# Passing over the padding places of two edge orders in the indirect DMAs of a graph network

**Profile.** One profiled execution on the slowest core, in us unless ns is written; L12 is line 12 of the kernel. 1 busy time (PEld: TensorE's weight loads), 2 busy tenths in 40 slices (PEclk: granted clock), 3 DMA queues, 4 the chain that ended last, 5 costly groups with the idle time before them and its releaser, 6 DMA issues. The chain is left out here.

```text
span 8592.6 us, 67264 instructions
## 1 busy us (share of the span) xinstructions
PE 4748.4 (55%) x17004; PEld 2934.9 (34%) x17004; DVE 3569.0 (42%) x9196; ACT 1509.2 (18%) x5199; POOL 5249.3 (61%) x5611
## 2 busy tenths in 40 slices
PE   3202234454447777687555553777777876654444
PEld 1100013343335555543333332222223663333332
DVE  4201013333335555563222224444446875244445
ACT  0000001010013333321000002222223874000000
POOL 5577756666666666622666662666665882466664
PEclk6655557777678888888666666888888998766666
DMA  3001012222235555544333335666666884333333
GB/s 97 2 3 39 15 39 91 90 90 90 92 123 178 177 178 177 171 107 163 92 92 94 92 90 70 187 188 186 186 188 183 269 272 150 115 93 93 92 92 84
DMA packets 422536, 1037.58 MB, mean 121 GB/s; under 512 B 159993, under 2 KB 188189, under 8 KB 415516
## 3 DMA queue, kind: packets, MB, share of 16 engines
q0 software_dynamic: 223616, 552.46, 23.0%
q1 hardware_dynamic: 198556, 480.95, 17.6%
HBM read 716.74 MB, written 316.30 MB: 120 GB/s over the span
## 5 line engine op out<-in xcount | busy, mean ns | idle before, releaser
L932 POOL DMA_INDIRECT rel_rows<-relation_rows,g_rec x1640 | 1560.0, 951 | 1170.9 <-issue 464.5
L944 PE MATMUL rel_sums<-rel_rows,rel_hot 128*128 128x256 f32 x3280 | 1195.8, 506 | 1177.6 <-issue 507.6
L944 PEld LDWEIGHTS rel_sums<-rel_rows,rel_hot 128*128 128x128 f32 x3280 | 784.4, 251 | 1589.5 <-issue 1196.9
L971 DVE TENSOR_TENSOR g_acc<-rel_sums,g_acc 128x256 f32 x1224 | 517.3, 423 | 1539.1 <-DMA first_w<-in_L_gnn_basis 731.6
L1896 POOL DMA_INDIRECT nmax_rows<-messages,g_rec x832 | 786.9, 946 | 563.7 <-issue 241.0
L768 POOL DMA_INDIRECT rows_by_src<-spread_rows,g_rec x832 | 800.9, 963 | 470.6 <-issue 246.2
L834 POOL DMA_INDIRECT both_rows<-batch_normed,g_rec x832 | 789.8, 949 | 455.4 <-issue 224.7
L605 POOL DMA_INDIRECT records_by_dst<-sort_ring_rec,sort_ring_place x784 | 821.4, 1048 | 377.1 <-issue 238.1
L743 PE MATMUL spread_p_r<-g_big,spread_hot_t 128*128 x1664 | 562.6, 497 | 602.8 <-issue 328.6
L1944 DVE TENSOR_TENSOR g_big<-nmax_short,g_big 128x512 f32 x832 | 575.5, 692 | 654.9 <-PE nmax_short L1917 303.2
L1917 PE MATMUL nmax_short<-nmax_rows,g_ident_b 128*128 128x512 bf16 x2496 | 793.5, 433 | 0.0
(11 more groups left out here) (438 smaller groups left out, 5556.0 us busy)
## 6 DMA issues: line engine op xcount, KB each, us to landing
kept_rows<-nmax_rows SPq DMA_DIRECT2D x208, 536.0 KB
g_big<-kept_rows SPq DMA_DIRECT2D x208, 536.0 KB
both_out_rows<-rows_by_src SPq DMA_DIRECT2D x202, 520.0 KB
att_local_row<-local_of_edge SPq DMA_DIRECT2D x52, 512.0 KB
rel_rows<-relation_rows,g_rec POOLq DMA_INDIRECT x1640
relation_rows<-mix_table SPq DMA_DIRECT2D x25, 1024.0 KB
relation_rows<-fin_table SPq DMA_DIRECT2D x25, 1024.0 KB, 3.9
rows_by_src<-spread_rows,g_rec POOLq DMA_INDIRECT x832
```

The source lines that it names most:

```text
L932: pool.indirect_dma_start(rows[:, slot(n).start + q, 0:words], None, table, bass.IndirectOffsetOnAxis(ap=g.numbers[k][:, n * GRP + q, word ...
L944: last = nc.tensor.matmul(sums[:, unit % slots, 0:width], hot[:, j, :], rows[:, j, :], start=of == 0, stop=of == GRAIN[k] - 1)
L971: nc.vector.tensor_tensor(at, sums[:, unit % slots, 0:width], at, ALU.add).then_inc(added, 1)
```

**Timings so far.**

| what | value |
|---|---|
| time, median of 3 runs | 8593.02 us (8591.91 to 8600.35) |
| profiled execution, its time | 8594.4 us |
| profiled execution, its span | 8592.6 us |
| GpSimd busy | 5249.3 us, 61% of the span |
| TensorE matmuls busy | 4748.4 us, 55% |
| VectorE busy | 3569.0 us, 42% |
| ScalarE busy | 1509.2 us, 18% |
| software DMA queue (the indirect DMAs) | 223616 packets, 552.46 MB, 23.0% of the 16 engines' span |
| hardware DMA queue | 198556 packets, 480.95 MB, 17.6% |

**Reference program.**

```python
# layer 0: gated, sums over both directions
a_in  = segment_sum(feat_in[src]  * iw[:, None], dst)
a_out = segment_sum(feat_out[dst] * ow[:, None], src)
# layer 1: by relation
t = einsum('nd,rdo->rno', h, weight);  agg = segment_sum(t[etype, src], dst)
# layer 2: attention, with self loops
alpha = leaky_relu(s_i[dst] + s_j[src], 0.2);  m = segment_max(alpha, dst)
a = exp(alpha - m[dst]);  a = a / segment_sum(a, dst)[dst]
out = segment_sum(xj * a[:, :, None], dst)
# layer 3: by relation, the other direction
out = segment_sum(xt[edge_type, dst], src)
```

**Modification.** A padding place now carries the index 2 ** 20 in the records (for the gathers in words 0 and 1, for the scatter in word 7, and in the rows of order 1 the number in column D + 1). Each indirect DMA of the five passes gets `bounds_check`, the last valid row, with `oob_is_err=False`: an index above it is passed over, and nothing is copied for it. The scatter of the records in the sort stays without one. As a gather leaves the row of such a place as it was, VectorE clears the ring ahead of each gathering pass, and GpSimd waits for the clearing of a slot before it fills it for the first time. The spare columns that took the padding rows of the scatter are no longer addressed.

```diff
--- before.py
+++ after.py
@@ -53,7 +53,7 @@
 RW = 8
 W_ROW = D + 4
 SEG = DH + 3
-TRASHES = 32
+SKIP = 2 ** 20
 SHARE = 2
 ROWC = CHP + 2 * BUCKETS
 FULL_PAIRS = E // (2 * P)
@@ -171,7 +171,6 @@
         running, rest_of = early[0:B32, 2 * EC:3 * EC], early[0:B32, 3 * EC:4 * EC]
         rank, pos = early[:, 4 * EC:5 * EC], early[:, 5 * EC:6 * EC]
         pos_i = early[:, 6 * EC:7 * EC].bitcast(I32)
-        trash = early[:, 7 * EC:7 * EC + CHP].bitcast(I32)
         tile_b = m.sb("tile_b", [P, 2, EC], BF16)
         in_h = (T * D * 2) // EC
         hots_h = g.big[:, 0:T * D].bitcast(BF16)[:, 0:in_h * EC].rearrange("p (b c) -> p b c", c=EC)
@@ -305,11 +304,13 @@
             c.step(nc.vector.memset(hole_row[:], 0.0))
             c.step(nc.vector.memset(empty, 0.0))
             c.wait()
+            nc.vector.memset(hole_row[:, D + 1:D + 2], float(SKIP))
             nc.vector.memset(hole_row[:, D + 2:D + 3], -1.0)
             nc.vector.memset(empty[:, :, 2], -1.0)
-            dve.wait_ge(numbered, 2)
+            nc.vector.memset(empty[:, :, 0:2], float(SKIP))
+            dve.wait_ge(numbered, 1)
             nc.vector.tensor_copy(spare_f[:], spare_i[:])
-            nc.vector.tensor_copy(empty[:, :, 7], trash).then_inc(filled, 1)
+            nc.vector.memset(empty[:, :, 7], float(SKIP)).then_inc(filled, 1)
             nc.vector.memset(zeros[:], 0.0)
             dve.wait_ge(edges_in, 240)
 
@@ -576,9 +577,6 @@
         @block.gpsimd
         def _(pool):
             nc.gpsimd.iota(spare_i[:], [[0, 1]], base=P * (CHP + 2), channel_multiplier=2 * P).then_inc(numbered, 1)
-            nc.gpsimd.iota(early[:, 7 * EC:7 * EC + TRASHES * -(-CHP // TRASHES)].bitcast(I32),
-                           [[0, -(-CHP // TRASHES)], [1, TRASHES]], base=CHP,
-                           channel_multiplier=ROWC).then_inc(numbered, 1)
             nc.gpsimd.memset(row_of[:], 0.0).then_inc(masks, 1)
             nc.gpsimd.memset(pick[:], 0.0).then_inc(masks, 1)
             nc.gpsimd.memset(below[:], 1.0).then_inc(masks, 1)
@@ -766,8 +764,8 @@
                     pool.wait_ge(row_made, n + 4)
                     for q in range(GRP):
                         pool.indirect_dma_start(rows_dram.ap(), bass.IndirectOffsetOnAxis(
-                            ap=g.numbers[0][:, n * GRP + q, 7:8], axis=0), rows[:, slot(r).start + q, :], None
-                            ).then_inc(landed[r % SRING], 16)
+                            ap=g.numbers[0][:, n * GRP + q, 7:8], axis=0), rows[:, slot(r).start + q, :], None,
+                            bounds_check=P * ROWC - 1, oob_is_err=False).then_inc(landed[r % SRING], 16)
 
             in_full(turn_of)
 
@@ -786,6 +784,7 @@
         far = m.sb("far", [P, 2, GRP, P])
         sums = m.ps("sums", [P, 4, 512])
         out_sums = m.ps("out_sums", [P, 4, 512])
+        blank = m.sem("blank")
         ready, hot_ready, far_made, out_hot_ready, summed, out_summed, added, out_added, kept = (
             m.sem(n) for n in ("ready", "hot_ready", "far_made", "out_hot_ready", "summed", "out_summed",
                                "added", "out_added", "kept"))
@@ -830,9 +829,12 @@
             for n in range(GROUPS):
                 if n >= RING:
                     pool.wait_ge(summed, n - RING + 1)
+                else:
+                    pool.wait_ge(blank, n + 1)
                 for q in range(GRP):
                     pool.indirect_dma_start(rows[:, slot(n).start + q, 0:D], None, h_dram.ap(), bass.IndirectOffsetOnAxis(
-                        ap=g.numbers[0][:, n * GRP + q, 0:1], axis=0)).then_inc(landed[n % RING], 16)
+                        ap=g.numbers[0][:, n * GRP + q, 0:1], axis=0),
+                        bounds_check=NP - 1, oob_is_err=False).then_inc(landed[n % RING], 16)
 
         @block.tensor
         def _(pe):
@@ -891,6 +893,8 @@
                     at = target(0, g.acc[:], unit)
                     nc.vector.tensor_tensor(at, sums[:, unit % 4, 0:width], at, ALU.add).then_inc(added, 1)
 
+            for n in range(RING):
+                nc.vector.memset(rows[:, slot(n), 0:D], 0.0).then_inc(blank, 1)
             build(0)
             build(1)
             for n in range(GROUPS):
@@ -928,9 +933,12 @@
             for n in range(groups):
                 if n >= ring:
                     pool.wait_ge(summed, n - ring + 1)
+                else:
+                    pool.wait_ge(blank, n + 1)
                 for q in range(GRP):
                     pool.indirect_dma_start(rows[:, slot(n).start + q, 0:words], None, table, bass.IndirectOffsetOnAxis(
-                        ap=g.numbers[k][:, n * GRP + q, word:word + 1], axis=0)).then_inc(landed[n % ring], 16)
+                        ap=g.numbers[k][:, n * GRP + q, word:word + 1], axis=0),
+                        bounds_check=NP * R - 1, oob_is_err=False).then_inc(landed[n % ring], 16)
 
         @block.tensor
         def _(pe):
@@ -956,8 +964,10 @@
                 last.then_inc(hot_ready, 1)
 
             tiles = []
-            for n in range(ahead):
-                build(n)
+            for n in range(ring):
+                nc.vector.memset(rows[:, slot(n), :], 0.0).then_inc(blank, 1)
+                if n < ahead:
+                    build(n)
             for n in range(groups):
                 if n + ahead < groups:
                     build(n + ahead)
@@ -1820,7 +1830,7 @@
         local_turn, local_made, local_out = (m.sem(n) for n in ("local_turn", "local_made", "local_out"))
         freed, scored, taken, vec, turn, reduced, placed, away_ready = (m.sem(n) for n in (
             "freed", "scored", "taken", "vec", "turn", "reduced", "placed", "away_ready"))
-        emptied, scores_in = m.sem("emptied"), m.sem("scores_in")
+        emptied, scores_in, blank = m.sem("emptied"), m.sem("scores_in"), m.sem("blank")
         landed = [m.sem(f"landed_{r}") for r in range(RING)]
         stored = [m.sem(f"stored_{r}") for r in range(RING)]
         kept_at = kept_dram.ap().rearrange("(p c) w -> p c w", c=CH)
@@ -1892,9 +1902,12 @@
             for n in range(GROUPS):
                 if n >= RING:
                     pool.wait_ge(freed, n - RING + 1)
+                else:
+                    pool.wait_ge(blank, n + 1)
                 for q in range(GRP):
                     pool.indirect_dma_start(rows[:, n % RING * GRP + q, :], None, msg_dram.ap(), bass.IndirectOffsetOnAxis(
-                        ap=g.numbers[0][:, n * GRP + q, 0:1], axis=0)).then_inc(landed[n % RING], 16)
+                        ap=g.numbers[0][:, n * GRP + q, 0:1], axis=0),
+                        bounds_check=N - 1, oob_is_err=False).then_inc(landed[n % RING], 16)
 
         @block.tensor
         def _(pe):
@@ -1928,6 +1941,8 @@
         def _(dve):
             c = Count(dve, vec)
             v = Vector(nc, dve, c)
+            for r in range(RING):
+                nc.vector.memset(rows[:, r * GRP:(r + 1) * GRP, :], 0.0).then_inc(blank, 1)
             nc.vector.memset(g.scores[:, T - 1, :, :], 0.0).then_inc(emptied, 1)
             nc.vector.tensor_scalar(minus_ident[:], g.ident_b[:], -1.0, None, ALU.mult)
             nc.vector.tensor_scalar(minus_local[:], g.rec[0][:, :, 2], -STEP, None, ALU.mult).then_inc(placed, 1)
```

**Estimate beforehand.** The prediction took GpSimd's issue beat and the ring's delay, not bandwidth, as the limit. Comparison +103, stops -35, passed-over places -35 and memsets +5 on 8593 gave 8631, say 8630 us, range 8470 to 8890 us.

**After the run.** Slower: a run takes 0.78% more time than it did.

The changed kernel takes 8662.76 us (median of 8 runs, 8652.93 to 8671.75), the kernel before 8595.5 us (8 runs). The ratio is 1.0078, with a 95% interval of 1.0067 to 1.0089: slower by 67 us. The profiled execution has a span of 8661.4 us.

What follows compares the result with a forecast made beforehand.

Steps and rivals of the forecast that it cites:

- The time and its direction: Whole kernel: 8630 us, range 8470 to 8890; faster by over 0.2% 0.30, within 0.2% 0.20, slower 0.50.
- The comparison: Bounds check of each index in the 4136 indirect DMAs: 25 ns more an issue, +103 us, with no row pricing it.
- The dearer case of 75 ns an issue: Indirect DMAs of the five passes: the check costs 75 ns an issue, adding 310 us, time near 8880 us.
- The stops: GpSimd's stops in the passes: give back perhaps 35 us, since a slower issue arrives later at the same wait.
- The beat of GpSimd: GpSimd in the first relation pass: a 1.25 us beat, 831 beats making 1039 of 1180 us; beat and ring's delay limit.
- a full ring's wait for a landing: GpSimd's stops, about 140 us in the first relation pass: a full ring waits there for a landing.
- Passed-over places: Padding places in the five passes' indirect DMAs: passing them over saves some 35 us.
- the way to a faster kernel: Indirect DMA issues: comparison free, passed-over places shorten them by half the bound, 8480 us; faster by over 0.2% given 0.30.
- The memsets: Clearing ahead of the passes: holds back only the first issue, about 1 us each, +5 us.
- wait for landed rows: DVE, PE and ACT wait for landed rows (569.3 us of DVE in one pass), so turn nothing round by themselves.

**Why the prediction held in its range and where its steps failed.**

The main cause of the measured loss of 67 us is an instruction that the source doesn't show. Given a constant bound, each of the 4136 checked DMAs gets a register instruction of GpSimd ahead of it. With the bound put into a register once a pass, and all else of the change kept, the kernel took 0.9946 of the time before (8481.3 us against 8530.9) in place of 1.0078. The difference of 0.0132 is about 113 us of 8595; in three of the passes, traced in one session, it is 78 us of 3693. From the other side, the kernel before with nothing but one more GpSimd instruction an issue, a semaphore increment, took 1.0104 (8665.3 us against 8575.8).

- The time and its direction. 8630 us was forecast, 8470 to 8890 as the range, slower at 0.50. Measured were 8662.8 us. That the number came near is luck: two errors of opposite sign offset each other, a charge for the comparison that the kernel doesn't pay in time, and a charge for the register instruction that was missing.
- The comparison was to lengthen an issue by an estimated 25 ns, +103 us. That it lengthens the issue is right, and the size was off: a gather's issue went from 946 to about 998 ns, the scatter's from 963 to 992, 198 us in sum. But this is not what made the kernel slower. With the bound in a register once a pass and nothing passed over, the issues were as long (4130 us in all) and the time was 0.9987 of before. (The dearer case of 75 ns an issue was given as near 8880 us; 8593 and 310 make 8903, before anything is given back.)
- The stops were to give back 35 us. They gave back 119 us in the changed kernel, and 197 us in the one with the bound in a register and nothing passed over (826 to 630 us, in different sessions), which is the whole price of the check. The beat of GpSimd looked like the bound, as 1.25 us times 831 issues was 88% of a pass. It was not: the remaining 12% were the give that took up a slower beat.
- A stop was to be a full ring's wait for a landing. This step fails for the long stops of the relation passes. GpSimd waits there on the semaphore that TensorE raises after a group, and at the 49 stops of over 2 us in the changed kernel the issue comes 20 to 39 us after the recorded end of that group's matmuls, together with VectorE, which waits for the same signal. By the profile the signal is late, not the rows. With 12 groups of rows in place of 8 in the relation passes the stops stayed at 130 us each and the kernel took 1.0021, but there a shorter one-hot ring was waited for in turn, so what a deeper ring alone would do isn't shown.
- Passed-over places were to save 35 us, and as the way to a faster kernel they were to shorten the issues. They don't shorten them: the last issues of a pass, with all 128 places passed over, took 0.99 to 1.00 us like all others. What they save is data (28.6 MB less). With the register instruction in place that gave nothing: the ratios were 1.0078 and 1.0065 with overlapping intervals, and in three passes of one session the lengths 3692.7 and 3690.8 us. With the register set once a pass it was 0.9946 with passing over and 0.9987 without, about 35 us, but from two sessions, so that gain is argued and not shown.
- The memsets were to hold back only the first issue, +5 us. Nothing contradicts it: the form with memsets and check but nothing passed over is at 0.9987.
- VectorE, TensorE and ScalarE were said to wait for landed rows. The row behind it was misread. VectorE's wait of 569 us (from 4100 to 5000 us, not in the whole pass), filed under a DMA, is a wait on TensorE's semaphore. Of TensorE's own idle time in these 900 us, 79.2 us ended with a landing of rows and 337.3 us with nothing that the profile names.
- Not in the forecast at all was the count of instructions. The sum looked for the price inside the issue, where it can be seen, and had no term for the stream around it.

How one more instruction makes the kernel slower can be read from the issue after a stop. It started 0.13 us (median) after VectorE's addition on the same signal in the kernel before, 0.62 us with the register instruction and 0.64 us with the semaphore increment; with the register set once a pass it was 0.13 us again. The additional instruction is hidden behind an issue and stands in the open after a stop, where it costs 0.50 us. The five passes of the changed kernel have 245 stops of over 1 us, which makes 122 us, an estimate, against the measured 113. In the three passes of one session it is 175 stops and an estimate of 88 us, against 78 measured. With the semaphore increment it is 294 stops and 147 us, against 90, so there the estimate is too high. No run changed this delay alone, so this account of the 113 us is an argument from the trace, while the runs show that the instruction is the cause.

What stays open is why TensorE's signal comes up to 39 us after the recorded end of its group, and what slows TensorE itself around a stop: in stretches of some 20 us it starts a matmul only every 1.4 to 3.5 us, with no wait that the profile names. The changed kernel fetches 32 more instruction packets (251 against 219, 0.27 MB), as does the one with the extra semaphore instruction, and the slow stretches look like an engine short of instructions while GpSimd's transfers run. That is an argument, not shown: no run changed the fetches alone. The trace doesn't bear it out in its simplest form, in which a stretch lasts until a packet comes: in the changed kernel neither instruction queue has a block between 4207.5 and 4248.5 us, and TensorE's slow stretch from 4226 to 4244 us begins and ends in between. 18 of the 22 stretches of relation pass 1 have no such block in them or in the 2 us before. The Trainium skill, "Runtime: NRT & Kernel Launch", section on instruction fetch mechanics, says that an engine's instruction memory is refilled in blocks of 16 KiB while it executes, at a cost that is mostly hidden. The trace agrees on blocks for queue q8 (2.38 MB in 145 packets, 16.4 KB each); the packets of q14 are half as large (8.2 KB), and whether the fetch stays hidden here no run can tell.

**What to carry to other kernels.**

Put a constant operand of an instruction that is issued thousands of times into a register once, outside the loop, and compare the counts of instructions of the two pages before anything else: 4163 more were the mark of what made this kernel slower. An engine with a steady beat through 88% of a stage looked like the bound here and wasn't one, because it still stopped for another: 119 of the 198 us of longer issues came out of the stops. An instruction that was hidden in a steady row of issues stood in the open after a wait, here with 0.50 us at each of some 245 stops (an estimate of 122 us). Take the reason for a stop from the source's wait, not from the releaser's name.

**What the runs showed of the hardware.**

- A bounds check lengthens the issue of an indirect DMA of 128 indices by 51 to 53 ns in a gather and about 29 ns in a scatter, whether an index is passed over or not.
- A row that is passed over is still part of a packet: the software queue had 223616 packets in both kernels, while 28.60 MB fell away. 6866 packets have 16 bytes for their four rows and took 11 ns each, where one of 4096 bytes took some 225 ns.
- One more instruction of GpSimd an issue, of either of two kinds, cost 0.8% to 1.3% of the time (1.0065 against 0.9987, 1.0104 against 1, 1.0078 against 0.9946) without changing an issue or the 0.30 us between two of them.
- TensorE can start matmuls only every 1.4 to 3.5 us for some 20 us, with no wait that the profile names, while GpSimd issues indirect DMAs; it was so 22 times in relation pass 1 of the changed kernel. The cause is open.
- The semaphore that TensorE raises after a group of matmuls can reach GpSimd and VectorE long after the recorded end of the group: 22 to 39 us at the 69 long stops of the relation passes before, 20 to 39 us at the 49 of the changed kernel. The cause is open.
- After a wait of GpSimd the indirect DMA starts 0.26 to 0.27 us after the semaphore's update, and 0.76 to 0.81 us after it with one register or semaphore instruction in between (medians of the spread, the sums in both directions and the maximum).
- In the kernels with one more instruction an issue, the second issue after a stop of over 2 us is at times late as well (over 0.6 us after the first): 8 of 210 stops in the changed kernel, 11 of 242 with the semaphore instruction. One of them in the changed kernel (1.68 us in place of 0.30):

```profile
4177.31 0.99 POOL L939 DMA_INDIRECT rel_rows<-relation_rows,g_rec  x1 [5.72 <-DMA records_by_dst<-g_big]
4179.99 1.02 POOL L939 DMA_INDIRECT rel_rows<-relation_rows,g_rec  x1 [1.68 <-issue]
```

The kernel before (241 such stops) and the one with the register set once a pass (145) have none in the five passes.
